# A macaron block on one core: three stages in one program, and the dense down product as three fp32r terms

**Profile.** The page is one execution under the profiler, slowest core; times in us unless marked ns, Lnnn a source line. Parts: engine busy times, 40 slices in busy tenths (PEclk is TensorE's granted clock), DMA queues, the critical chain, the costliest instruction groups (busy, mean ns, idle before and its releaser), DMA issues. The chain is left out here.

```text
span 3626.7 us, 58627 instructions
## 1 busy us (share of the span) xinstructions
PE 3405.1 (94%) x21064; PEld 2878.7 (79%) x21064; DVE 1757.8 (48%) x5881; ACT 1241.4 (34%) x2160; POOL 1420.0 (39%) x1459
## 2 busy tenths in 40 slices
PE   7999999999999779899899999979999999999998
PEld 6888879999999646666666666648888889999998
DVE  5555533232332257777777677745555432333332
ACT  3333311111111135555555565543333311111111
POOL 0000024555554456666666566510000045555553
PEclk9999999999999779999999999989999999999999
DMA  3222258888887256556655655632222377788884
GB/s 123 71 73 77 78 195 289 268 263 265 266 264 267 38 127 148 146 140 149 153 139 142 150 145 143 149 110 79 78 78 78 92 268 265 262 266 266 264 269 136
DMA packets 270752, 614.57 MB, mean 169 GB/s; under 512 B 55792, under 2 KB 178736, under 8 KB 253360
## 3 DMA queue, kind: packets, MB, share of 16 engines
q1 hardware_dynamic: 233136, 553.71, 48.3%
q0 software_dynamic: 37376, 57.71, 8.3%
HBM read 404.02 MB, written 71.99 MB: 131 GB/s over the span
## 5 line engine op out<-in xcount | busy, mean ns | idle before, releaser
L594 PE MATMUL d_up<-d_e_xT,d_held_w 128*128 128x160 f32 x6144 | 866.4, 299 | 1.5 <-ACT d_e_xT L750 1.3
L594 PEld LDWEIGHTS d_up<-d_e_xT,d_held_w 128*128 128x128 f32 x6144 | 842.6, 190 | 3.6 <-issue 2.4
L455 POOL TENSOR_TENSOR d_e_unused<-d_e_unused 128x1 f32<-128x1 f32 x192 | 51.2, 267 | 1532.1 <-DVE d_cum_idx L904 983.4
L1796 DVE CUSTOM_DVE_ANT_0 at_ring<-at_ring,at_mask 128x512 f32<-128x512 f32 (+3 forms) x1024 | 491.0, 510 | 265.2 <-PE at_ring L1477 263.5
L955 DVE TENSOR_TENSOR d_e_hT<-d_up,d_e_silu 128x480 f32<-128x480 f32 x256 | 168.2, 657 | 864.7 <-ACT d_e_silu L759 864.6
L604 PE MATMUL d_down<-d_e_hT,d_held_w 128*128 128x160 f32 x3072 | 440.6, 300 | 6.0 <-DVE d_e_hT L955 2.0
L604 PEld LDWEIGHTS d_down<-d_e_hT,d_held_w 128*128 128x128 f32 x3072 | 423.3, 190 | 12.8 <-issue 12.8
L1630 ACT ACTIVATE at_prob<-at_score 128x512 f32<-128x512 f32 (+1 forms) x704 | 373.2, 561 | 127.1 <-PE at_score L1524 122.9
L759 ACT ACTIVATE d_e_silu<-d_up 128x480 f32<-128x480 f32 x256 | 146.3, 571 | 761.4 <-PE d_up L594 761.4
L1477 PE MATMUL at_ring<-at_stacks 96*128 96x512 f32 (+3 forms) x1024 | 322.9, 370 | 87.2 <-DMA at_stacks<-at_parts 61.3
L1477 PEld LDWEIGHTS at_ring<-at_stacks 96*128 96x128 f32 x1024 | 191.2, 205 | 246.4 <-DMA at_stacks<-at_parts 71.9
(11 more groups left out here) (204 smaller groups left out, 5163.9 us busy)
## 6 DMA issues: line engine op xcount, KB each, us to landing
d_held_w<-in_experts SPq DMA_DIRECT2D x128, 2304.0 KB, 10.1
at_stacks<-at_parts SPq DMA_DIRECT2D x768, 128.0 KB, 2.4
xtab<-d_xln SPq DMA_DIRECT2D x32, 512.0 KB, 3.4
at_rot_ks<-at_lat_k SPq DMA_DIRECT2D x128, 128.0 KB, 2.1
at_rot_qs<-at_lat_q SPq DMA_DIRECT2D x128, 128.0 KB, 2.1
d_xin<-in_x SPq DMA_DIRECT2D x16, 512.0 KB, 5.4
d_xres<-in_x SPq DMA_DIRECT2D x16, 512.0 KB, 4.6
x<-d_xout SPq DMA_DIRECT2D x16, 512.0 KB, 3.1
```

Source lines behind the costliest of these rows:

```text
L594: last = pe.matmul(dst[:, j * CAP:(j + 1) * CAP], e_w1[k][:, c, o:o + P], e_xT[:, c, k, :], start=(c == 0), stop=(c == CC - 1))
L1796: last = dve.tensor_tensor_reduce(w[:, j * width:(j + 1) * width], w[:, j * width:(j + 1) * width], mask[:, BLK - width:BLK], -1.0, 3.0e38 ...
```

**Old kernel.**

| what | value |
|---|---|
| time, median of 3 | 3629.01 us |
| the profiled execution | 3628.38 us, span 3626.7 us |
| PE busy | 3405.1 us, 94% of the span |
| DVE, ACT busy | 48%, 34% |
| down product, L562, both ffns | 1536 instructions of 128x256, 346.3 us busy; a weight load takes 193 ns on average |
| up product, L550, both ffns | 2304 instructions of 128x512, 920.7 us busy |
| one product with SiLU on DVE, L878 | 689 ns for 128x512 |
| one SiLU on ACT, L701 | 599 ns for 128x512 |
| 2500 to 2900 us (dense part): PE, DVE, ACT busy | 398.21, 207.38, 143.76 of 400 us, clock granted 1.00 |
| 1200 to 1300 us (ffn to attention) | PE busy 61.85 of 100 us, clock granted 0.71 |
| 2400 to 2500 us (attention to ffn) | PE busy 78.43 of 100 us, clock granted 0.86 |

**Computes.**

```python
x = L0_attn_x                                   # 16 x 512 tokens, 256 channels, fp32
x = x + 0.5 * ffn(layernorm(x))
x = x + attention(layernorm(x))                 # 16 heads, latent 32, causal
x = x + 0.5 * ffn(layernorm(x))                 # the same weights again

def ffn(x):
    h = x @ shared_w1.T                         # 256 -> 2 * 768
    x1, x2 = split(h, 2)
    shared_out = x1 * silu(x2) @ shared_w2.T    # 768 -> 256
    gates = softmax(x @ wg.T)                   # 64 experts
    w, idx = top_k(gates, 8);  w = w / sum(w)
    # each expert: its tokens by rank (160 at most), the same swiglu with its own weights,
    # the rows weighted by w and added at their tokens
    return shared_out + combined
```

**Patch.** All stages now queue into one program without barriers; the attention's preparation on TensorE waits only for the last weighted expert rows, and the second ffn for the last projection taken and for all but the last result of the attention to be stored. The down product takes three fp32r terms for each product and goes by inner tile, so it can begin while the last inner tile isn't ready; this needs a rounding copy on ScalarE and a subtraction on VectorE for each inner tile. Softmax and top eight of the next block stand under the downs, and its ranks are made behind the second pair of ups of that block. Splits of weights move to GpSimd, and the buffers are laid out anew.

```diff
-                def downs(b, q):
-                    need(pe, out_ready, 2 * b.i + q - 1)
-                    for t in range(2 * q, 2 * q + 2):
-                        for f in range(FC):
-                            pe_ready = b.i * FC + f + 1
-                            if t == 0:
-                                pe.wait_ge(h_ready, pe_ready)
-                            last = pe.matmul(down[q][:, (t % 2) * C:(t % 2 + 1) * C],
-                                             hT[b.odd][:, f, t * P:(t + 1) * P], w2[:, f, :],
-                                             start=(f == 0), stop=(f == FC - 1))
+            def downs(b, parts):
+                if 0 in parts:
+                    need(pe, out_ready, 2 * b.i)
+                for f in parts:
+                    pe.wait_ge(h_ready, b.i * FC + f + 1)
+                    for t in range(TPB):
+                        for h, w in ((h_hi, w2_hi), (h_hi, w2_lo), (h_lo, w2_hi)):
+                            last = pe.matmul(down[t // 2][:, (t % 2) * C:(t % 2 + 1) * C],
+                                             h[:, f, t * P:(t + 1) * P], w[:, f, :],
+                                             start=(f == 0 and t % 2 == 0 and h is h_hi and w is w2_hi),
+                                             stop=(f == FC - 1 and h is h_lo), skip_group_check=True)
...
                 def turn(b, more):            # TensorE, from the second block on
...
-                    for f in range(1, FC):
-                        up(b, f)
+                up(b, 1)
                     if more:
+                    ranks(b)
+                up(b, 2)
+                up(b, 3)
+                if more == 1:
+                    pe.wait_ge(cum_read, NBLK - 1)
                         ranks(b.plus(1))
-                    downs(b, 0)
-                    if not more:
+                up(b, 4)
+                up(b, 5)
+                if more:
+                    downs(b, range(FC))
+                else:
+                    downs(b, [0, 1, 2, 3])
                         pe.wait_ge(cum_read, NBLK)
                         turn_rows(0)
-                    downs(b, 1)
-                    if not more:
+                    downs(b, [4])
                         turn_rows_tail(0)
+                    downs(b, [5])
...
+            def rounds(b, f):                 # ScalarE
+                act.wait_ge(prod_ready, b.i * FC + f + 1)
+                act.activation(h_hi[:, f, :], silu[f % 2][:], ACT.Copy).then_inc(h_hi_ready, 1)
...
                 def product(b, f):            # VectorE
                     dve.wait_ge(silu_ready, b.i * FC + f + 1)
-                    need(dve, down_ready, 2 * (b.i - 1))
-                    dve.tensor_tensor(hT[b.odd][:, f, :], up1[f % 2][:], silu[f % 2][:], ALU.mult)\
+                dve.tensor_tensor(silu[f % 2][:], up1[f % 2][:], silu[f % 2][:], ALU.mult).then_inc(prod_ready, 1)
+            def lo(b, f):
+                dve.wait_ge(h_hi_ready, b.i * FC + f + 1)
...
+                dve.tensor_tensor(h_lo[:, f, :], silu[f % 2][:], h_hi[:, f, :].bitcast(F32), ALU.subtract)\
                        .then_inc(h_ready, 1)
...
+                if more == 2:                 # VectorE's order in most blocks
+                    product(b, 0)
+                    route_a(b.plus(1))
+                    lo(b, 0)
+                    product(b, 1)
+                    lo_xT(b.plus(1))
+                    lo(b, 1)
+                    product(b, 2)
+                    cum_out(b)
+                    lo(b, 2)
+                    product(b, 3)
+                    ln_stats(b.plus(2))
+                    lo(b, 3)
+                    product(b, 4)
+                    lo(b, 4)
+                    product(b, 5)
                         ln_apply(b.plus(2))
+                    route_b(b.plus(1))
+                    lo(b, 5)
                         route_c(b.plus(1))
+                    route_d(b.plus(1))
                         out_sum(b)
                         return
...
+            pe.wait_ge(src_weighed, E)        # attention, TensorE
                 pe.wait_ge(const_in, 16 * N_CONST)
...
+        def wait_free(eng):                   # what the second ffn waits for
+            wait_taken(eng, ("proj", BATCH - 1, 1))
+            eng.wait_ge(out_kept, 16 * (BATCH - 1))
```

More of the change, by code:

```diff
@@ L129, in token_major, with sync, gpsimd, tensor @@
     return dram[bass.ds(i * BLK, BLK), :].rearrange("(t p) n -> p t n", p=P)
+class Stage:
+    def sync(self, part):
+        self.on_sync = part
+    def gpsimd(self, part):
+        self.on_gpsimd = part
+    def tensor(self, part):
+        self.on_tensor = part
+    def scalar(self, part):
+        self.on_scalar = part
+    def vector(self, part):
+        self.on_vector = part
 @dataclass
@@ L140 @@
     xln: object
-    xT: object
+    w1: object
     xT_hi: object
@@ L154, in sb, with ffn @@
         return ctx.enter_context(nc.sbuf_tensor(f"{tag}_{name}", shape, dt))
[L156 to L159, removed]
+    xin, xres = [sb(f"xin{b}", [P, TPB, C]) for b in range(2)], [sb("xres0", [P, TPB, C])]
+    with nc.sbuf_tensor(f"{tag}_w1", [P, CC, 2 * F], F32) as w1:
+        pass
+    xres.append(sb("xres1", [P, TPB, C]))
+    xout = [sb(f"xout{b}", [P, TPB, C]) for b in range(2)]
+    return DenseBuffers(xin, xres, sb("xln1", [P, TPB, C]), w1, sb("xT_hi1", [P, CC, BLK], FR),
+                        sb("xT_lo1", [P, CC, BLK], FR), [sb(f"silu{b}", [P, BLK]) for b in range(2)], xout,
                         [sb(f"gates_out{b}", [P, TPB, E]) for b in range(2)], [sb(f"cum{b}", [E, BLK]) for b in range(2)])
-def ffn(nc, tag, src, acc, xtab, cumtab, cend_dram, a, own, load_next=None):
+def ffn(nc, tag, src, acc, xtab, cumtab, cend_dram, a, own, load_next=None, wait_free=None, src_kept=None):
     WE = CC * 2 * F + FC * C
@@ L240, in ffn @@
         erow = sb("erow", [P, NG, CH])
+        with nc.sbuf_tensor(f"{tag}_tri_f", [P, TPB, BLK], F32) as tri_f:
+            pass
         cend_all = sb("cend_all", [P, E, NT])
@@ new lines, in _, with settle, gather_cum, gather_x @@
+        @block.gpsimd
+        def _(pool):
+            if wait_free:
+                wait_free(pool)
+            st = Steps(pool, held)
+            st.step(pool.memset(zrow[:], 0.0))
+            st.step(pool.memset(brow[:], 1.0e9))
+            st.step(pool.memset(e_unused[:], 0.0))
+            pool.wait_ge(w1_hi_ready, 2)
+            for k in range(1, FC):
+                pool.tensor_tensor(w1_piece(w1_lo[:], [k]), w1_piece(w1, [k]), w1_piece(w1_hi[:], [k]).bitcast(F32),
+                                   ALU.subtract).then_inc(pool_set, 1)
+            pool.wait_ge(const_in, 16 * N_CONST)
+            pool.tensor_copy(tri[:], tri_f[:]).then_inc(pool_set, 1)
+            pool.wait_ge(w1_hi_ready, 3)
+            pool.tensor_tensor(w2_lo[:], w2[:], w2_hi[:].bitcast(F32), ALU.subtract).then_inc(pool_set, 1)
+            def settle():
+                st.settle()
+                st.step(pool.tensor_tensor(e_unused[:, 0:1], e_unused[:, 1:2], e_unused[:, 2:3], ALU.add))
+            st.settle()
+            def gather_cum(g):
+                pool.wait_ge(cum_idx_ready, g + 1)
+                need(pool, token_ready, g)
+                settle()
+                for j in range(CH):
+                    pool.indirect_dma_start(cum_rows[:, j, :], None, cumtab,
+                                            bass.IndirectOffsetOnAxis(ap=cum_idx[:, j:j + 1], axis=0))\
+                        .then_inc(cum_in, 16)
+            def gather_x(g):
+                pool.wait_ge(x_idx_ready, g + 1)
+                need(pool, e_turned, 2 * g)
+                need(pool, wy_ready, g)
+                settle()
+                for j in range(CH):
+                    pool.indirect_dma_start(x_rows[:, j, :], None, xtab,
+                                            bass.IndirectOffsetOnAxis(ap=x_idx[:, j:j + 1], axis=0))\
+                        .then_inc(x_rows_in, 16)
+            def add_y(g, k):
+                pool.wait_ge(y_ready, g * GRP + k + 1)
+                if k == 0:
+                    pool.wait_ge(y_idx_ready, g + 1)
+                if g == 0 and k == 0:
+                    for b in range(2):
+                        pool.wait_ge(out_kept[b], 16 * (NBLK // 2))
+                need(pool, y_added, 32 * (g * GRP + k))
+                settle()
+                for idx, rows in ((y_idx[g % 2], y[g % 2]), (yt_idx[g % 2], yt[g % 2])):
+                    pool.indirect_dma_start(acc, bass.IndirectOffsetOnAxis(ap=idx[:, k:k + 1], axis=0),
+                                            rows[:, k, :], None, compute_op=ALU.add).then_inc(y_added, 16)
+            pool.wait_ge(pad_kept, 16 * 4)
+            for b in range(2):
+                pool.wait_ge(tables_kept[b], 48 * (NBLK // 2))
+            gather_cum(0)
+            gather_x(0)
+            gather_cum(1)
+            def group(g, more):
+                if more >= 1:
```

(312 more changed lines are left out.)

1837 lines of the change are left out of this document (791 added, 1046 removed).

**Effect.** Faster: a run takes 1.3% less time than it did.

The kernel takes 3578.51 us after the change (median of 4 runs, 3572.34 to 3582.95) and 3627.67 us before it (median of 4): a ratio of 0.9868, with a 95% interval of 0.9847 to 0.9889. That is 49 us less, 1.3%; the forecast was 83 us less. The profiled executions span 3578.2 and 3626.7 us, 48.5 us apart.

A forecast was written before the change was run, and what follows sets the result against it. The prediction took TensorE to bound the dense parts, busy 398.21 of 400 us. Its terms, 59 - 10 + 15 + 8 + 8 + 3 = 83 us saved, gave 3546 us, with a range of 3520 to 3580 us.

The forecast's parts named there:

- The cheaper product: Downs of each dense block: 72 fp32r instructions take 8.6 us instead of 10.46 us, 1.85 us a block, 59 us over 32.
- strongest way to a slower kernel: Downs: 193 ns weight loads don't hide, 13.9 us a block, 110 us over 32, kernel about 3705 us; chance of slower 0.06.
- The price on ScalarE and VectorE: Each block's copies and subtractions: about 3.6 us on ScalarE, 4.1 us on VectorE; 0.3 us a block left for stalls.
- The first block, 15 us forecast: First block of both ffns: 5.45 us idle for ranks and some 2 us at the lower clock go, about 15 us saved.
- The last blocks, 8 us forecast: Last block of both ffns: its 3.01 us idle and some of what follows go, about 8 us saved.
- The missing barriers, 8 and 3 us forecast: Attention's preparation starts at about 1216.6 instead of 1224.83 us, 8 us; second ffn's first load comes 3 us sooner.
- 59 us from the product: Downs of all 32 blocks: gain from fp32r instructions at 1.85 us a block, before stalls.
- less 10: Dense blocks: stalls allowed at 0.3 us a block, 10 us in all, taken off the gain.
- 34 us from the edges: Waits saved at first blocks (15 us), last blocks (8), the attention's preparation (8) and the second ffn's first load (3).

**Why the prediction was right in direction, and where its sum failed.**

**The cheaper product: right.** The forecast was that TensorE bounds the dense parts and that 72 fp32r instructions of 256 columns at 0.12 us each would take 8.6 us where 48 fp32 ones took 10.46 us, 1.85 us less a block. The trace after the change has starts 0.12 us apart, and the downs take 8.70 and 8.88 us in turn. This is the main cause of the 49 us: with the down product alone put back to plain fp32 the kernel took 3627.72 us, 0.9997 of the time before, interval 0.9986 to 1.0009, and its dense parts took 43.5 us more than those of the kernel after. The forecast's strongest way to a slower kernel, that weight loads of 193 ns would not hide behind 256 columns and cost 110 us, needed 13.9 us for a block's downs; they take 8.88 us.

**The price on ScalarE and VectorE: right in the middle blocks.** 0.3 us a block was left for stalls because the last subtraction would come about when the sixth inner tile needs it, which leaves 1.55 us of gain. The downs stall for some 0.06 and 0.24 us there, in turn, and against the run with fp32 downs a middle period (one block's transposes to the next block's) is 1.57 us shorter. The middle period fell by more than that, from 30.8 to 28.95 us, but this nearly equals the 1.85 us by chance: the run with fp32 downs already has periods up to 0.5 us shorter than before, 3.9 us in all, a gain from the rest of the change that the forecast didn't have.

**The first block, 15 us forecast: the step that failed.** The forecast took the 5.45 us wait for the ranks, with the lower clock after it, as lost to nothing else. The wait did go. But the first blocks of the two ffns take 51.8 and 51.3 us instead of 49.9 and 50.7, so they lose 2.5 us together, although their downs are cheaper too. Two new waits took its place. TensorE stands 6.36 us at the end of the block for the third block's normed rows, because softmax and top eight now stand ahead of them in VectorE's queue; with the norm moved ahead of them it stands 2.34 us, and the two blocks together take 8.0 us less. And it stands 3.5 and 3.3 us behind the second product with SiLU, because two Newton steps of 128x4 on VectorE (they refine a reciprocal for the norm), 0.16 us each, took 1.65 and 3.42 us while GpSimd ran the long splits that the change gave it. With those splits on VectorE the steps took 0.16 us and TensorE had no wait there, but VectorE's own 2.98 us of splits then made it wait 3.61 us behind the fourth product. In the second ffn both waits are again followed by instructions at the lower clock, with ups 0.43 us apart instead of 0.23 us: the granted clock of its first block is 0.80, and was 0.82 before. The 6.36 us wait also costs the period after it, which takes 31.4 and 31.5 us at a granted clock of 0.92 and 0.91, about 2.5 us over the others; with the norm moved ahead it took 29.1 and 30.3 us at 1.00 and 0.95.

**The last blocks, 8 us forecast: failed as well.** The wait for a product with SiLU before the last downs went; it had been 3.01 us in the first ffn and 6.00 us in the second. But TensorE then waited 2.58 us in both for the last block's ranks, 1.46 and 2.37 us for the fourth product, and 4.77 and 4.47 us for the gathered token rows. Only the first three products go ahead of the whole search for the experts' tokens, and not all six, as the section on the change says: VectorE makes the second half of the search ahead of the fourth. In the second ffn the search for the tokens starts on VectorE at 2847.8 us, right behind the sum of the block before, its two gathers follow, and TensorE turns the rows at 2876.37 us, when the second gather has landed. This chain sets the end of the dense part, and cheaper downs change little there: with fp32 downs the last two blocks took 69.4 and 68.9 us, 0.9 and 0.4 us more. It also got slower, since the second expert's weights are now asked for while the rows are under way: the rows landed in a median of 7.0 us instead of 3.1 us, and with that load held back the wait for them vanished and the stretch was 6.3 and 7.6 us shorter, of which the experts lost 7.1 us again. So from there to the first expert only 0.5 us were saved in both ffns, where the cheaper downs and the removed wait together had been counted at about 15.

**The missing barriers, 8 and 3 us forecast: 3.7 and 2.2 us.** The attention's preparation did start 8.3 us sooner relative to the last expert. It then waited 9.81 us in its middle, since VectorE's queue has the norm of the first rows ahead of what TensorE needs next, and VectorE waited 6.15 us for the load of these rows, which must hold the last expert's sums. By the trace, a queue in order kept most of the wait that the barrier had made; no run changed this order. The second ffn's first load is asked for 0.48 us after the last store instead of 3.4 us, which brings its first transposes 2.2 us nearer to the attention's last product.

In all, the forecast had 59 us from the product, less 10, and 34 us from the edges. The middle blocks gave 44.7 us, 40.8 us from the cheaper product and 3.9 us from the rest of the change. The edges together, the downs of their own blocks included, gave 3.9 us. The measured 3578.51 us lies at the slow end of the forecast's 3520 to 3580 us; that it lies inside is owed to the width of the range and not to the sum, whose 34 us for the edges failed almost whole.

**What to carry to other kernels.**

A cheaper instruction pays in full only where its engine is bound block after block; at the ends of a stage the next wait stands close behind the one that is taken away, so count only the distance to that next wait. When work moves under another stretch or to another engine, list what stands behind it in that engine's queue, and which engine shares a port or the DMA engines with it. And when barriers go, the order of each queue is still there: one early wait for late data holds all that is queued behind it.

**What the runs showed of the hardware.**

VectorE instructions of 128x4 with both inputs in SBUF took 1.65 and 3.42 us instead of 0.16 us beside GpSimd instructions of 2.36 and 3.47 us, and ended within 0.03 us of them, while a reciprocal with one input, during the first of them, took 0.16 us. The Trainium skill ("SBUF — State Buffer", section Who interferes with whom) says that a VectorE instruction with two SBUF inputs contends with a GpSimd instruction that reads SBUF, and that one with at most one SBUF input, outside the two-port modes, doesn't. It calls the shared pair of ports an exclusive lock, for which the order of issue decides who blocks. These rows agree in all three points: GpSimd's instruction started first both times, by 0.73 and 0.08 us.

Weight loads of 128x128, 191 ns on average, hid behind fp32r products of 256 columns: 72 products, each with its own load, started 0.12 us apart at a granted clock of 1.00, but for one late operand. And a transfer of 2.3 MB of weights lengthened the landing of gathered rows: gathers ahead of it landed in 2.9 and 3.0 us, those beside it in 7.0 to 8.1 us.
